# A decoder's first attention: value products of four head groups at once, and the rotation one tile ahead

## What was changed

The value products are made for four key heads together (two pairs, six units): each part has four matmuls, on four tiles of 32 columns, and follows at units 6g+8 to 6g+10. PT0 becomes a ring of nine units instead of two times three. For its room the context is quantised into its own buffer, and the probabilities P0 take the place of the quantised copy. In the rotation TensorE projects two tiles ahead, VectorE rotates the next tile before its eviction and splits after it, and one more of the six evictions goes to ScalarE. Some output steps of the first sequence move by one unit. In `attention_plan` a query projection now comes after a value product of the same step.

```diff
@@ -48,8 +48,8 @@
 BLOCK, NBLK, TOPK = 32, 128, 16
 
 HEADS0 = (0, 2, 4, 6, 1, 3, 5, 7)
-ACT_TURNS = (0, 2, 4, 5)
-DVE_TURNS = (1, 3)
+ACT_TURNS = (0, 1, 2, 4, 5)
+DVE_TURNS = (3,)
 
 E, RANK = 4, 8
 ER = E * RANK
@@ -147,8 +147,6 @@
 
     early = {s: [] for s in range(NQT)}
     late = {s: [] for s in range(NQT)}
-    for h in range(REP):
-        late[q_steps[h]].append(("q", h, int(h == 0)))
     for c in range(n_ktr):
         if not normed:
             early[NQT - 1].append(("ktr", c, 1))
@@ -159,6 +157,8 @@
     for p in range(NQT // 2):
         s = 2 * p + LAG + 2
         late[s % NQT].append(("pv", p, -(s // NQT)))
+    for h in range(REP):
+        late[q_steps[h]].append(("q", h, int(h == 0)))
     for h in range(REP):
         if normed:
             late[q_steps[h] + 1].append(("ssq", h, int(h == 0)))
@@ -267,7 +267,9 @@
 
 
         r = region(R0)
-        C2h = r("C2h", [P, 2, KC, D], F32R)
+        P0 = r("P0", [P, 3, 8, P])
+        r = region(R0 + size([P, 2, KC, D], F32))
+        C2h = at("C2h", [P, 2, KC, D], F32R, r.end)
         C2raw = r("C2raw", [P, 2, KC, D])
         LATE1 = r.end
         Woh0 = r("Woh0", [P, KC, D], F32R)
@@ -300,10 +302,8 @@
         Lsum = at("Lsum", [P, 2, 2, REP, KV0], F32, RR_AT)
         Lrec = at("Lrec", [P, 2, 2, REP, KV0], F32, RR_AT + 512)
         nmax0 = at("nmax0", [P, 4, 8], F32, RR_AT + 1024)
-        PT0 = at("PT0", [P, 2, 3, 2, 4, P], F32, WQKV_AT)
-        assert size([P, 2, 3, 2, 4, P], F32) <= 2 * size([P, KC, QKV0], F32)
-        r = region(STAGE0_END)
-        P0 = r("P0", [P, 3, 8, P])
+        PT0 = at("PT0", [P, 9, 2, 4, P], F32, WQKV_AT)
+        r = region(max(STAGE0_END, WQKV_AT + size([P, 9, 2, 4, P], F32)))
         RBC = r("RBC", [P, 2, D])
         OTf = r("OTf", [P, 2, D])
         assert r.end <= top - size([P, NT, D], F32), r.end
@@ -1525,6 +1525,7 @@
                                ACT.Copy).then_inc(pj_raw, 1)
 
             projected(0)
+            projected(1)
             for t in range(NT):
 
                 act.wait_ge(qp_hi, 2 * t + 2)
@@ -1535,8 +1536,8 @@
                 act.activation(KP[:, :, 64:96].rearrange("p k (s d) -> p k s d", d=DH0),
                                KP[:, :, 0:16].bitcast(F32).unsqueeze(2)
                                .to_broadcast([P, KV0, 2, DH0]), ACT.Copy).then_inc(qp_dup, 1)
-                if t + 1 < NT:
-                    projected(t + 1)
+                if t + 2 < NT:
+                    projected(t + 2)
                 for i in ACT_TURNS:
                     n = 6 * t + i
                     act.wait_ge(kq_tr, n + 1)
@@ -1569,10 +1570,10 @@
             def turned0_act(u):
 
                 act.wait_ge(t0_done, 2 * u + 1)
-                if u >= 6:
-
-                    act.wait_ge(pv0_done, 3 * (u // 3 - 1))
-                act.activation(PT0[:, (u // 3) % 2, u % 3, 0, :, :],
+                if u >= 9:
+
+                    act.wait_ge(pv0_done, 3 * ((u - 9) // 6) + 3)
+                act.activation(PT0[:, u % 9, 0, :, :],
                                PS[4].rearrange("p (k n) -> p k n", n=P), ACT.Copy).then_inc(t0_act, 1)
 
             def spread_act(b):
@@ -1596,7 +1597,7 @@
                 if u == 15:
                     spread_act(0)
                 exps0(u)
-                if u == 17:
+                if u == 18:
                     outputs_hi(0)
                 if u >= 2 and (u - 2) % 3 == 0:
                     turned0_act(u - 2)
@@ -1734,9 +1735,10 @@
                     ins.then_inc(kq_tr, 1)
 
             project0(0)
+            project0(1)
             for t in range(NT):
-                if t < NT - 1:
-                    project0(t + 1)
+                if t < NT - 2:
+                    project0(t + 2)
                 turn_qk(t)
             pe.wait_ge(cb, 5)
             pe.wait_ge(kq_act, 4 * len(ACT_TURNS))
@@ -1789,29 +1791,27 @@
                                            ident[:, :])
                     ins.then_inc(t0_done, 1)
 
-            def pv0(m, part):
-
-                b = m // 4
+            def pv0(g, part):
+
+                b = g // 2
                 if part == 0:
-                    pe.wait_ge(t0_act, m + 1)
-                    pe.wait_ge(t0_dve, dve_turns(3 * m))
-                    if m == 0:
+                    pe.wait_ge(t0_act, 2 * g + 2)
+                    pe.wait_ge(t0_dve, dve_turns(6 * g + 5))
+                    if g == 0:
                         pe.wait_ge(vz, 1 + 2 * NT)
-                else:
-                    pe.wait_ge(t0_dve, dve_turns(3 * m + 2))
-                if m == 4 and part < 2:
+                if g == 2 and part < 2:
 
                     pe.wait_ge(o0_mul, part + 1)
                 out, tile = PS[6 + int(part > 0)], 2 * b + int(part == 2)
-                for j in range(2):
-                    kv = HEADS0[(2 * m + j) % 8]
-                    col = slice(32 * (kv // 2), 32 * (kv // 2) + 32)
+                for j in range(4):
+                    kv = HEADS0[(4 * g + j) % 8]
+                    row = 32 * (kv // 2)
+                    dst = out[row:row + 32, :].rearrange("p (e h n) -> p e h n", e=2, n=P)
+                    u = 6 * g + 3 * (j // 2)
                     if part == 0:
-                        dst = out[col, :].rearrange("p (e h n) -> p e h n", e=2, n=P)
-                        src = PT0[:, m % 2, 0, :, 2 * j:2 * j + 2, :]
+                        src = PT0[:, u % 9, :, 2 * (j % 2):2 * (j % 2) + 2, :]
                     else:
-                        dst = out[col, :].rearrange("p (e h n) -> p e h n", e=2, n=P)
-                        src = PT0[:, m % 2, 1 + j, :, part - 1:4:2, :]
+                        src = PT0[:, (u + 1 + j % 2) % 9, :, part - 1:4:2, :]
                     ins = pe.matmul(dst, Vz[:, tile, kv, :], src, start=(kv % 2 == 0 and part < 2),
                                     stop=(kv % 2 == 1 and part != 1))
                 ins.then_inc(pv0_done, 1)
@@ -1831,7 +1831,7 @@
                                         skip_group_check=True)
                     ins.then_inc(rb_done, 1)
 
-            for u in range(28):
+            for u in range(29):
                 if u < 24:
                     scores0(u)
                 if u == 15:
@@ -1840,9 +1840,8 @@
                     turn0(u - 2)
                 if u == 25:
                     spread(1)
-                for part, m in ((0, u - 4), (1, u - 5), (2, u - 6)):
-                    if m >= 0 and m % 3 == 0 and m < 24:
-                        pv0(m // 3, part)
+                if u >= 8 and (u - 8) % 6 < 3:
+                    pv0((u - 8) // 6, (u - 8) % 6)
 
             pe.wait_ge(wo0_s, 2)
             pe.wait_ge(rb_act, 4)
@@ -2018,14 +2017,15 @@
             rotated(0)
             split_qk(0)
             for t in range(NT):
+                if t + 1 < NT:
+                    rotated(t + 1)
                 for i in DVE_TURNS:
                     n = 6 * t + i
-                    if i == DVE_TURNS[-1] and t + 1 < NT:
-                        rotated(t + 1)
-                        split_qk(t + 1)
                     v.wait_ge(kq_tr, n + 1)
                     v.tensor_copy(QT[:, 4 * i:4 * i + 4, t * P:(t + 1) * P],
                                   PS[n % 4].rearrange("p (k n) -> p k n", n=P)).then_inc(kq_dve, 1)
+                if t + 1 < NT:
+                    split_qk(t + 1)
 
             def max0(u):
 
@@ -2038,13 +2038,13 @@
 
             def turned0(u):
 
-                if u >= 6:
-                    v.wait_ge(pv0_done, 3 * (u // 3 - 1))
+                if u >= 9:
+                    v.wait_ge(pv0_done, 3 * ((u - 9) // 6) + 3)
                 for e in range(2):
                     if e == 0 and u % 3 == 0:
                         continue
                     v.wait_ge(t0_done, 2 * u + e + 1)
-                    v.tensor_copy(PT0[:, (u // 3) % 2, u % 3, e, :, :],
+                    v.tensor_copy(PT0[:, u % 9, e, :, :],
                                   PS[4 + e].rearrange("p (k n) -> p k n", n=P)).then_inc(t0_dve, 1)
 
             def recip0(b):
@@ -2054,7 +2054,7 @@
 
             def outputs_scaled(b, i):
 
-                v.wait_ge(pv0_done, 12 * b + (12 if i else 10))
+                v.wait_ge(pv0_done, 6 * b + (6 if i else 4))
                 v.wait_ge(rb_act, 2 * b + i + 1)
                 if b:
                     v.wait_ge(o0_lo, i + 1)
@@ -2076,9 +2076,9 @@
                     max0(u)
                 if u == 13:
                     recip0(0)
-                if u == 16:
+                if u == 17:
                     outputs_scaled(0, 1)
-                if u == 18:
+                if u == 19:
                     outputs_lo(0, 0)
                     outputs_lo(0, 1)
                 if u == 25:
```

## The computation

```python
X = _layernorm(x)
Q = apply_rope((X @ Wq).reshape(Bs, Ts, 32, 16))
K = apply_rope((X @ Wk).reshape(Bs, Ts, 8, 16))
V = (X @ Wv).reshape(Bs, Ts, 8, 16)
scores = jnp.einsum('bkgtd,bksd->bkgts', Qh, Kh) / 4
scores = jnp.where(causal, scores, -jnp.inf)
attn = jax.nn.softmax(scores, axis=-1)
out = jnp.einsum('bkgts,bksd->bkgtd', attn, Vh)
x = x + out.reshape(Bs, Ts, 512) @ Wo
q1, q2 = fake_quant(_layernorm(x)), fake_quant(ctx)   # clip(round(x / s + z), 0, 255)
x = x + q1 @ q2
```

## Baseline

| | |
|---|---|
| time, median of 3 (lowest, highest) | 1533.97 us (1529.96, 1534.49) |
| profiled execution, its span | 1535.21 us, 1533.4 us |
| busy over the span: TensorE, VectorE, GpSimd, ScalarE | 93%, 61%, 51%, 39% |
| granted TensorE clock, mean | 0.975 |
| the chain that ended last, by engine | TensorE 79%, VectorE 9%, issue 5%, ScalarE 3%, DMA 3% |
| rotation and projection tiles, first attention's units, its output | about 13 to 48 us, 49 to 130 us, 130 to 136 us |

### Profiler output for the unedited kernel

How to read it: one execution, slowest core, us unless ns; L and a number is a source line. 1 busy time by engine, 2 the same in 40 slices (tenths; PEclk the granted TensorE clock), 3 DMA queues, 4 the chain that set the end, 5 groups by cost and what they waited for, 6 DMA issues and landing times.

```text
span 1533.4 us, 25763 instructions
## 1 busy us (share of the span) xinstructions
PE 1428.3 (93%) x7720; PEld 1215.8 (79%) x7720; DVE 935.9 (61%) x1846; ACT 597.1 (39%) x1301; POOL 788.9 (51%) x869
## 2 busy tenths in 40 slices
PE   7898789899999999999978999999999999999958
PEld 6555687688888888888767889888898989898845
DVE  7777785566665656657553574646556564656544
ACT  4774562433343433334223343434333343424311
POOL 2912353756556655655354563736464655646330
PEclk9999899999999999999999999999999999999978
DMA  4100351677777867777732664655647474746640
GB/s 157 49 1 15 137 179 56 216 255 233 247 227 251 262 215 239 241 247 250 240 111 82 204 220 152 201 168 171 199 146 230 135 234 141 235 132 211 194 129 28
DMA packets 200462, 269.85 MB, mean 176 GB/s; under 512 B 12594, under 2 KB 144050, under 8 KB 199890
## 3 DMA queue, kind: packets, MB, share of 16 engines
q1 hardware_dynamic: 200402, 269.12, 54.8%
HBM read 167.36 MB, written 101.71 MB: 175 GB/s over the span
## 4 chain that ended last, share of the span: by engine, by line
PE 79%; DVE 9%; issue 5%; ACT 3%; DMA 3%; POOL 1%; ACTq 0%; SPq 0%; POOLq 0%; DVEq 0%
PE bank L863 20%; PE bank L747 17%; PE bank L748 16%; PE bank L749 16%; PE bank L1882 3%; PE bank L1909 2%; PE bank L837 1%; DVE negm L1046 1%; DMA moved<-PR 1%; DMA PD<-moved 1%; ACT P L1562 1%; PE bank L1815 1%; PE bank L1788 1%; PE bank L1732 1%; POOL PR L1177 1%
## 5 line engine op out<-in xcount | busy, mean ns | idle before, releaser
L1177 POOL TENSOR_SCALAR PR<-PR,lrec 128x768 f32<-128x768 f32 x256 | 234.1, 915 | 448.4 <-DVE lrec L1059 448.4
L863 PE MATMUL bank<-PT,V 128*128 128x256 f32 x1536 | 364.2, 388 | 24.2 <-issue 23.4
L863 PEld LDWEIGHTS bank<-PT,V 128*128 128x128 f32 x1536 | 290.8, 195 | 64.1 <-issue 26.8
L1067 DVE STREAM_TRANSPOSE PT<-PD 128x768 f32<-128x768 f32 x256 | 248.4, 971 | 50.2 <-DMA PD<-moved 48.3
L953 ACT ACTIVATE PR<-bank,nmx,qsc 128x768 f32<-128x768 f32 x128 | 127.1, 993 | 291.2 <-DVE nmx L1051 287.2
L957 ACT ACTIVATE PR<-bank,negm 128x768 f32<-128x768 f32 x128 | 115.5, 902 | 253.5 <-DVE negm L1054 248.2
L747 PE MATMUL bank<-KTh,qTh 128*128 128x512 f32 (+1 forms) x512 | 187.5, 366 | 13.9 <-ACT PR L953 5.6
L748 PE MATMUL bank<-KTl,qTh 128*128 128x512 f32 (+1 forms) x512 | 173.1, 338 | 0.0
L749 PE MATMUL bank<-KTh,qTl 128*128 128x512 f32 (+1 forms) x512 | 172.7, 337 | 0.0
L1054 DVE TENSOR_REDUCE negm<-bank 128x1 f32<-128x768 f32 x128 | 121.3, 948 | 29.4 <-PE bank L749 27.1
L1046 DVE TENSOR_REDUCE negm<-bank 128x1 f32<-128x768 f32 x128 | 121.0, 946 | 15.7 <-PE bank L749 14.5
(11 more groups left out here) (255 smaller groups left out, 2989.0 us busy)
## 6 DMA issues: line engine op xcount, KB each, us to landing
moved<-PR SPq DMA_DIRECT2D x256, 384.0 KB, 2.9
PD<-moved SPq DMA_DIRECT2D x256, 384.0 KB, 3.6
WQraw<-in_wq SPq DMA_DIRECT2D x64, 256.0 KB, 3.9
WOraw<-in_wo SPq DMA_DIRECT2D x64, 256.0 KB, 4.1
WKVraw<-in_wkv SPq DMA_DIRECT2D x16, 512.0 KB, 4.6
GUraw<-in_gu SPq DMA_DIRECT2D x8, 896.0 KB, 5.2
WDraw<-in_wd SPq DMA_DIRECT2D x7, 512.0 KB, 3.3
C2raw<-in_ctx SPq DMA_DIRECT2D x1, 2048.0 KB, 10.7
```

The lines of the kernel that those rows point to most:

```text
L863: ins = pe.matmul(m[:, 0:2 * P], V[:, base + k, :], PT[:, i % 2, k, :], start=(k == 0), stop=(k == KT6 - 1))
L1067: v.transpose(dst.rearrange("p k (c j) -> p c k j", c=4), PD[:, t % 4, :].rearrange("p (c k i) -> p c k i", c=4, i=32))\
L1177: pool.tensor_scalar(PR[:, t % 4, :], PR[:, t % 4, :], lrec[:, t % 4:t % 4 + 1], 1.0, ALU.mult, ALU.mult).then_inc(s.pn, 1)
```

## On the chip

The kernel now needs 1.3% more time.

| | before | after |
|---|---|---|
| time, median (lowest, highest), four runs each | 1533.39 us (1529.96, 1534.49) | 1552.82 us (1548.93, 1553.81) |
| profiled execution, its span | 1535.21 us, 1533.4 us | 1553.19 us, 1551.4 us |
| first scores of the first attention | 48.94 us | 76.08 us |
| its 24 units, first scores to output projection | 81.25 us | 79.23 us |
| one round of the second late attention | 83.57 us | 82.60 us |

The change makes the kernel slower: the ratio is 1.0126, 95% interval 1.0102 to 1.0150. The traces split the 18.0 us at the end: 27.1 us lost before the first scores, 2.0 us won in the units, and 7.2 us won in the second late attention, whose scaled exponentials begin 25.5 us late and end 18.3 us late; the rest is some tenths on the way.

What follows compares the result with a forecast made beforehand. TensorE was taken to set the pace in the first attention, with ScalarE and VectorE close behind. Savings of 6 us in the units and 2.5 us in the rotation summed to 8.5 us, giving 1525.5 us, range 1518 to 1532.

Steps and rivals of the forecast that it cites:

- the in-place context is off the path: Quantising the context in place and the ring's addresses were taken to lie off the path; no time was counted for them.
- The rotation's 2.5 us: Rotation: projecting two tiles ahead and rotating before the copies removes perhaps half of TensorE's 5.1 us gap, saving 2.5 us.
- the gap as 5.1 us: Rotation: TensorE was said to have nothing between transposes ending at 38.64 and those starting at 43.73, 5.1 us.
- The units' 6 us: First attention's units: of the time taken off TensorE by products in fours, 6 us was counted as saved.
- 10 us off TensorE: First attention's value products: 12 fours replace 24 pairs, taking 10 us off TensorE, between 8 and 12.5 us.
- the best case: First attention's value products: if four column tiles overlap as two do, a four costs 1.04 us and 12.5 us go.
- The bursts that the prediction named: First attention: products now come in bursts, three units in six, with scores only double-buffered; part of why 6 us was counted.
- The strongest way to the other side: Products: four column tiles run as two pairs in turn, bursts of 2 us hold up scores and ScalarE; time 1536 us.

## Afterwards

### Why the prediction was wrong

**Main cause.** GpSimd's long operations between SBUF buffers (1.9 to 7.3 us each, 41 us in all) hold up VectorE's operations between SBUF buffers, and the change made the two meet. GpSimd started its first long operation at 37.86 us in place of 43.63, while VectorE still had tiles to split and rotate. Of these 5.8 us, 3.2 come from the last projection, which now stands ahead of the transposes of tile 1: GpSimd waits for it before it spreads V (35.02 us in place of 38.23). The other 2.6 come from the spreading: beside the rotation its eight small operations had taken 4.40 us, each ending 0.10 to 0.13 us behind a VectorE operation, and in their new place they took 1.84. VectorE's split of tile 2 moved the other way, from 34.98 to 37.27 us, since it waits for the transposes of tile 1, which now had one projection more ahead of them. VectorE's operations of 0.2 to 0.8 us took 2 to 7 us, the first scores came 27.1 us late, and the kernel took 1552.8 us in place of 1533.4. With GpSimd's long work alone moved early in the old kernel, where it met the first two tiles, the time was 1565.2 us (1534.2 before); with GpSimd held back in the new one it was 1525.9 us, and with the rotation part alone put back as before, 1526.1 us.

The Trainium skill, "SBUF — State Buffer", section "SBUF: two separate sides", says that GpSimd shares a pair of SBUF ports with VectorE's operations that run in a two-port mode or have two SBUF inputs (these only against a GpSimd operation that reads SBUF), and that whoever starts first keeps it for the whole instruction. The trace agrees for the copy of 128x128 values, which took 7.09 us and ended with GpSimd's operation, and the copy out of PSUM did not wait at all (0.68 us). It differs for VectorE's operations with two SBUF inputs, which ended about 5.1 us into GpSimd operations of 7.1 to 7.3 us. That the ports are the reason rests on the Trainium skill alone; the runs show who holds up whom.

**The step that failed.** The prediction counted 2.5 us won for the rotation part (projecting two tiles ahead, rotating before the copies). It cost 27 us: the first scores came at 76.08 us in place of 48.94, and at 49.32 with that part alone put back. The prediction looked at TensorE's gap before the last transposes and priced VectorE's work by its durations alone, without asking which engine the earlier projection would release; GpSimd's start stands in no term of its sum. What it did say of GpSimd's work, that the in-place context is off the path, held as far as the place in memory goes: in that same run the kernel took 1526.1 us.

**The rotation's 2.5 us.** Wrong even without the collision: with GpSimd held back the first scores come at 49.04 us, against 48.94. In that run the rotation of tile 3 does start early, but its split waits for the transposes of tile 2, these for the split of tile 2, and that for the transposes of tile 1. Before, the last projection lay between the transposes of tiles 1 and 2 and covered a split; now it is done by then, and TensorE waits for two splits. The transposes of tiles 2 and 3 with GpSimd held back, and then those of tile 3 in the kernel before:

```profile
39.43 1.94 PE L1734 MATMUL bank<-ident,QP 128*128 128x128 f32 x16 [2.08 <-DVE KP L2013]
...
44.18 2.42 PE L1734 MATMUL bank<-ident,QP 128*128 128x128 f32 x16 [1.94 <-DVE KP L2013]
```

```profile
43.73 3.55 PE L1732 MATMUL bank<-ident,QP 128*128 128x128 f32 x16 [3.36 <-DVE KP L2013]
```

Two waits of 2.08 and 1.94 us stand in the place of one of 3.36, and the transposes of tile 3 begin at 44.18 us, against 43.73 before. The wait was split, not taken out. The prediction had also read the gap as 5.1 us: the chain's row of transposes ends where the chain turns to VectorE (38.64), while TensorE went on with tile 2 and was idle only for the last 3.36 us.

**The units' 6 us.** The prediction took 10 us off TensorE by making the products in fours, and let 6 of them reach the end. The fours were right, the 6 us two to three times too large. The products fell from 24.9 to 12.4 us of TensorE time, by the 12.5 us of the best case, but the units took 79.2 us (79.1 with GpSimd held back, 78.3 with the rotation undone) against 81.25. TensorE had been busy 18.3 to 19.4 of every 20 us; in two windows of the kernel after it is busy 16.4 to 17.2, so other engines hold it up more. The starts of ScalarE's copy (ACT PT), one in three units, and the products on the chain (PE) show why; first the chain of the kernel before, then that of the new one with GpSimd held back:

```profile
65.51 0.50 ACT PT L1575
...
67.20 0.98 PE bank L1815 x4
...
69.81 0.98 PE bank L1815 x4
...
74.20 0.50 ACT PT L1575
```

```profile
65.78 0.61 ACT PT L1577
...
73.50 0.50 ACT PT L1577
...
75.20 1.00 PE bank L1816 x8
...
77.83 1.00 PE bank L1816 x8
...
82.23 0.50 ACT PT L1577
...
90.30 0.49 ACT PT L1577
```

Three units took 8.69 us before. With products in fours, the stretch that holds them still takes 8.73 us, since two fours of 1.00 us lie on the chain where two pairs of 0.98 did (the third product runs off the chain in both kernels). The stretches around it, with no four on the chain, take 7.72 and 8.07 us: there ScalarE's exponentials and VectorE's maxima and copies make up the chain. The bursts that the prediction named kept half of the units at the old pace. (Its sum of VectorE's work, 47.9 us, should be 47.8, which changes nothing.)

**The second late attention.** The prediction counted nothing for the new order of query projection and value product there, and gave no reason. It gave 7 us: a round fell from 83.57 to 82.60 us, and the order alone brings the old kernel from 1534.2 to 1527.2 us. The wait for the turned keys (6.7 us in the stretch of six rounds) stood in the trace before.

**Luck.** With GpSimd held back the changed kernel took 1525.9 us, and the prediction was 1525.5. That the two are close is chance: its sum was 6 us for the units and 2.5 for the rotation, and the runs gave about 2 for the units, nothing for the rotation and 7 for the order, which it had not counted.

**The strongest way to the other side** that the prediction named, four column tiles running as two pairs in turn, did not come about: a four takes 0.99 us. The way that did come about, GpSimd meeting VectorE, was not among those it named.

### What to carry to other kernels

Before moving work forward, list what its completion releases on engines that are off the path, and look at what those will run beside: here GpSimd's long work, started 5.8 us earlier, cost 27 us, and one wait on GpSimd restored it. Work that starts just behind another engine's last operation (0.06 us here, in three runs) may be held back by that engine; once moved, it is held back no more. A VectorE operation that takes many times its usual time (here 7.09 us in place of 0.25), all of it counted as busy, is a sign of such a meeting; look for a GpSimd operation that ends where it ends. And halving an operation's time helps only in the stretches where it is issued: spread evenly it shortens each unit, in bursts it leaves the units of the burst as they were.

### What the runs showed of the hardware

- VectorE's operations with two SBUF inputs that met a GpSimd operation of 7.1 to 7.3 us near its start got through about 5.1 us into it (GpSimd at 50.07, VectorE's end at 55.14; 64.58 and 69.62; in the run with GpSimd early, 44.77 and 49.96), while copies of one SBUF input waited to its end (GpSimd from 57.38 to 64.60, VectorE's end 64.68). Why the two kinds differ was not tried.
- The holding up goes both ways: GpSimd's eight operations on 128x64 values took 1.84 us in all where VectorE was mostly not between SBUF buffers, and 4.40 us beside the rotation.
- On GpSimd the quantisation's add with a maximum, and minimum with an add, on 128x2048 values took 7.1 us each; its multiply with an add on the same buffer took 2.05 us when undisturbed.
- Matmuls on four tiles of 32 columns cost no more than on two: 0.99 us for four against 0.98 us for two, of 512 columns in 32-bit floats each.
